# Attention weights of a chunk's source tiles are added onto a chunk-wide buffer in place of one strided sum per chunk

## The chip, the cores and the metric

One core of one Trainium2 chip runs the kernel. The time is device time in microseconds (us), the median of three runs; all array data is float32.

## The reference, cut to what matters

A graph layer with 3327 nodes of 512 features, padded by the kernel to 26 tiles of 128 nodes. `adj` is a dense 0/1 matrix.

```
h       = x @ W_sa
s_left, s_right = h @ a_sa[0, :512], h @ a_sa[0, 512:]
scores  = s_left[:, None] + s_right[None, :]
e       = where(adj != 0, exp(-leaky_relu(scores, 0.01)), 0)
attn    = e / (sum(e, axis=1) + 1e-5)          # the sum over all sources
x_a     = attn @ h
x_b     = adj @ (x @ W_gcnb) + b_gcnb
out     = layernorm(x + sigmoid(attn_a * x_a + attn_b * x_b))
```

`attn_a` and `attn_b` are sigmoid gates of `adj @ x` and `x`. The change concerns the sum over the sources only, the denominator of `attn`.

## The kernel before, in words

**Tiling.** The kernel works on one tile of 128 target nodes after the other (`t` = 0 to 25). For each it forms on TensorE z2 = adj @ x (L546, L547) and z1 = e @ x (L573 to L575), both over all 26 source tiles, and then turns and projects them with the two weight matrices (`turn` L596, `project` L608). Every float32 operand is split into a high part in the fast matmul format (fp32r) and a low rest, so one product is two or three matmuls: x_hi and x_lo against adj, and e_hi with x_hi, e_hi with x_lo, e_lo with x_hi.

**Chunks.** The 26 source tiles are taken in six chunks of 5, 4, 4, 5, 4, 4. A chunk's weights lie in a buffer `e_raw` of 128 partitions (source nodes) by n source tiles by 128 targets. ScalarE computes relu and exp into it (`weights`, L434 and L439). Then VectorE runs `parts` for the chunk, four operations over n x 128 elements: it masks with the adjacency (L746), copies the high part e_hi (L750), sums over the chunk's n source tiles (L751, a reduction whose innermost axis has a stride of 128 elements), and subtracts for the low part e_lo (L754). Only e_lo releases the chunk's matmuls on TensorE. ScalarE has two `e_raw` buffers and may start a chunk when e_lo of the chunk two before it is done.

**The denominator.** L751 writes one row block `esum[:, c, :]` (128 x 128) for each chunk. After the last chunk `join_esum` (L762) reduces the six blocks to `esum_all`, which TensorE sums over the partitions in `denominator` (L586). In the last tile the join takes the first five blocks only, and the sixth chunk's block goes to TensorE by itself (L588).

**Order of work.** All engines run in an order written out by hand (`tile` in each engine's block), with semaphores between them. In VectorE's order the work of earlier tiles stands between the chunks of tile t: the gate dot products (L674), the scaling of z2 and z1 (L786, L801), the low parts of the turned tiles (`zt_rest`, L808), bias, residual and normalisation. The first two tiles have no z2 work in their chunks: it was done in the early stage, while x was loaded. `project` of tile t - 1 stands behind chunk 4 of tile t on TensorE and waits for L808, which stands behind chunk 5 on VectorE. The last tile runs all its z2 chunks first and its z1 chunks after them.

**GpSimd** splits the two weight matrices during the first two tiles (L382 and L384: 8 copies and 8 subtractions of 128 x 512), each pair when its load has landed. The last four of these loads stand on SyncE's queue behind adjacency loads that wait for the mask (L746) of chunks 3, 4 and 5 of the first tile and of chunk 0 of the second. Later it only does small steps of the layer norm (L410).

Of the kernel before, what the change touches and what calls it, by code (L numbers as in the profile page):

```python
# [5 lines left out]
ALU = mybir.AluOpType  # L6
ACT = mybir.ActivationFunctionType
AX_X = mybir.AxisListType.X
# [30 lines left out]
def adj_resnorm_kernel(nc, x, adj_t, w_sa, w_sa_t, a_sa, w_gcnb, b_gcnb, wa, ba, wb, bb, out):  # L39
# [17 lines left out]
    NC = len(CHUNKS)  # L57
# [6 lines left out]
    with ExitStack() as ctx:  # L64
# [6 lines left out]
        def sem(name):  # L71
            return ctx.enter_context(nc.semaphore(name))
# [6 lines left out]
        width = [CHUNKS[s][1] for s in range(RING)]  # L79
# [6 lines left out]
        esum = esums[:, 0:NC, :]  # L86
        esum_all = esums[:, NC:NC + 2, :]
# [78 lines left out]
        esum_ready, esum_all_ready = sem("esum_ready"), sem("esum_all_ready")  # L166
# [13 lines left out]
        def since(eng, s, value):  # L180

            if not isinstance(value, int) or value > 0:
                eng.wait_ge(s, value)
# [23 lines left out]
        def copies_before(t, c):  # L207

            return copied(t, c) - len(GROUPS)
# [13 lines left out]
        def adj_landed(eng, base, c):  # L223

            eng.wait_ge(adj_loaded[c % RING], base + (c // RING + (0 if c % RING == 0 else 1)) * 16)

        def loads_before(t, again=True):

            return t * (NC // RING * 16) + (EARLY // RING + (NC // RING if last(t) and again else 0)) * 16

        def first(t):
            return isinstance(t, int) and t == 0
# [4 lines left out]
        def last(t):  # L237
            return isinstance(t, int) and t == LAST

        def has_older(t):  # L240

            return not isinstance(t, int) or t >= 2
# [427 lines left out]
        def _(dve):  # L670
# [59 lines left out]
            def parts(t, parity, c):  # L730

                n = CHUNKS[c][1]
                s = c % RING
                e = e_raw[c % E_RING][:, 0:n, :]
                count = t * NC + (c + 1)
                dve.wait_ge(exp_done, count)
                if first(t) and c == 0:
                    mask = first_adj
                    dve.wait_ge(first_loaded, 16)
                else:  # L740
                    mask = adj[s][:, :, :]
                    adj_landed(dve, loads_before(t), c)
                if has_older(t) and not last(t):

                    dve.wait_ge(adj_r_ready, copies_before(t, c) + 1)
                nc.vector.scalar_tensor_tensor(e, mask, 0.0, e, ALU.not_equal, ALU.mult) \  # L746
                    .then_inc(masked, 1)
                dve.wait_ge(masked, count)
                since(dve, parts_used, t * NC + (c - RING + 1))
                nc.vector.tensor_copy(e_hi[s][:, :, :], e).then_inc(e_hi_ready, 1)  # L750
                nc.vector.tensor_reduce(esum[:, c, :], e.rearrange("p j i -> p i j"), AX_X, ALU.add) \  # L751
                    .then_inc(esum_ready, 1)
                dve.wait_ge(e_hi_ready, count)
                nc.vector.tensor_tensor(e_lo[s][:, :, :], e, e_hi[s][:, :, :].bitcast(F32), ALU.subtract) \  # L754
                    .then_inc(e_lo_ready, 1)

            def join_esum(t, parity):

                n = NC - 1 if last(t) else NC
                dve.wait_ge(esum_ready, t * NC + n)  # L760
                since(dve, den_ready, t - 1)
                nc.vector.tensor_reduce(esum_all[:, parity, :], esum[:, 0:n, :].rearrange("p c i -> p i c"), AX_X,  # L762
                                        ALU.add).then_inc(esum_all_ready, 1)

            def gate_dots(t, parity):
# [84 lines left out]
            def tile(t, parity):  # L850
                for c in range(NC):
                    if not (first(t) and c == 0):
                        parts(t, parity, c)
# [28 lines left out]
                    if c == 5:  # L882
                        if not first(t):
                            zt_rest(t - 1, 1)
                            zt_rest(t - 1, 0)
                        join_esum(t, parity)
                        if has_older(t):
                            normalise(t - 2, parity)

            negate_r(len(GROUPS) - 1)  # L890
            parts(0, 0, 0)
            copy_early(dve, nc.vector.tensor_copy, EARLY - 1)
            dve.wait_ge(x_lo_shared, shared_before(TILES))
# [11 lines left out]
            for c in range(3):  # L905
                parts(LAST, 1, c)
# [5 lines left out]
            parts(LAST, 1, 4)  # L912
            scale_z2(LAST, 1)
            join_esum(LAST, 1)
            parts(LAST, 1, 5)
            add_bias(LAST - 1, 0)
# [76 lines left out]
```

## Time and profile before

| | |
|---|---|
| median of three runs | 1010.31 us (1010.2 to 1011.22) |
| profiled execution, span from first to last instruction | 1010.0 us |
| TensorE busy | 970.0 us, 96% |
| VectorE busy | 817.8 us, 81% |
| ScalarE busy | 586.9 us, 58% |
| GpSimd busy | 143.4 us, 14% |
| mean granted TensorE clock | 0.986 |

The profile gives no time of the profiled execution besides its span; the span lies 0.3 us under the median of the runs. Matmuls are pipelined: one of 512 columns is shown as 0.39 us long, and the next starts 0.23 us after it. VectorE's operations overlap likewise by some hundredths of a microsecond, so in its timeline the distance from start to start is what an operation costs its engine.

### The profile page before, as it was taken

The page shows a single profiled execution, that of the slowest core. Times are in us where ns is not written, and L with a number is a line of the kernel's source. Part 1 is how long each engine was busy: PE and PEld are TensorE (multiplying, and loading weights), DVE is VectorE, ACT ScalarE, POOL GpSimd, SP SyncE. Part 2 cuts the span into 40 slices and gives each one's busy share as a digit, 9 for nine tenths or more (in the row PEclk, how much of TensorE's full clock was granted, in tenths as well). Part 3 has the DMA queues.
Part 4 walks back from the last instruction along what each step waited for, and adds up shares of the span by engine and source line. Part 5 has one row for each costly group of instructions (what it writes and reads, how often), then busy time and mean ns, then how long its engine had stood idle before and what let it go on. Part 6 is the DMA issues. An engine that isn't in the chain of part 4 may idle for free.

```text
span 1010.0 us, 15242 instructions
## 1 busy us (share of the span) xinstructions
PE 970.0 (96%) x4358; PEld 796.7 (79%) x4358; DVE 817.8 (81%) x1474; ACT 586.9 (58%) x1691; POOL 143.4 (14%) x373
## 2 busy tenths in 40 slices
PE   6777999999999999999999999999999999999996
PEld 3556788888888888888888888888888888888885
DVE  6989979779777877977977887797797797788476
ACT  4635757566645755665665565566565566457341
POOL 5533010011011011001101101101110110110111
PEclk8889999999999999999999999999999999999999
DMA  7753211210221121121021122112102102211220
GB/s 234 217 163 105 65 49 35 78 57 22 76 67 46 43 78 45 33 78 57 21 78 57 33 66 70 52 34 78 57 21 78 57 21 78 64 41 51 79 79 21
DMA packets 36163, 67.74 MB, mean 67 GB/s; under 512 B 4400, under 2 KB 6960, under 8 KB 36144
## 3 DMA queue, kind: packets, MB, share of 16 engines
q1 hardware_dynamic: 36144, 67.52, 22.1%
q8 instruction: 8, 0.13, 0.1%
q14 instruction: 11, 0.09, 0.0%
HBM read 60.69 MB, written 6.82 MB: 67 GB/s over the span
## 4 chain that ended last, share of the span: by engine, by line
PE 85%; DVE 8%; issue 4%; DMA 1%; ACT 0%; SPq 0%; POOL 0%; DVEq 0%; POOLq 0%; ACTq 0%
PE z L546 14%; PE z L547 14%; PE z L573 14%; PE z L575 14%; PE z L574 14%; PE proj L608 13%; DVE product L674 2%; PE zt L596 2%; DVE e_raw L746 1%; DVE e_lo L754 1%; DVE e_hi L750 1%; DMA adj<-adj_t_dram 1%; DVE adj_r L220 1%; DVE esums L751 1%; DMA work<-x_dram 1%
## 5 line engine op out<-in xcount | busy, mean ns | idle before, releaser
L546 PE MATMUL z<-x_hi,adj_r 128*128 128x512 f32 x676 | 274.6, 406 | 13.4 <-DVE x_lo L692 10.8
L573 PE MATMUL z<-x_hi,e_hi 128*128 128x512 f32 x676 | 265.8, 393 | 13.6 <-DVE e_lo L754 13.4
L547 PE MATMUL z<-x_lo,adj_r 128*128 128x512 f32 x676 | 267.8, 396 | 0.0
L434 ACT ACTIVATE e_raw<-l_row,r_col 128x128 f32<-128x128 f32 x676 | 214.5, 391 | 88.5 <-DVE e_lo L754 88.3
L575 PE MATMUL z<-x_hi,e_lo 128*128 128x512 f32 x676 | 264.4, 391 | 0.0
L574 PE MATMUL z<-x_lo,e_hi 128*128 128x512 f32 x676 | 264.4, 391 | 0.0
L439 ACT ACTIVATE e_raw<-e_raw,r_neg 128x128 f32<-128x128 f32 x676 | 215.3, 391 | 5.1
L447 ACT CAST adj_r<-adj 128x640 fp32r<-128x640 f32 x144 | 93.7, 651 | 200.1 <-DMA adj<-adj_t_dram 143.0
L746 DVE SCALAR_TENSOR_TENSOR e_raw<-adj,e_raw 128x512 f32<-128x512 f32 x155 | 113.5, 732 | 115.9 <-ACT adj_r L447 109.0
L751 DVE TENSOR_REDUCE esums<-e_raw 128x128 f32<-128x640 f32 x156 | 179.4, 1150 | 0.0
L573 PEld LDWEIGHTS z<-x_hi,e_hi 128*128 128x128 f32 x676 | 127.6, 189 | 43.8 <-DVE e_lo L754 17.1
L546 PEld LDWEIGHTS z<-x_hi,adj_r 128*128 128x128 f32 x676 | 129.6, 192 | 41.0 <-issue 8.1
L547 PEld LDWEIGHTS z<-x_lo,adj_r 128*128 128x128 f32 x676 | 129.7, 192 | 25.3
L575 PEld LDWEIGHTS z<-x_hi,e_lo 128*128 128x128 f32 x676 | 127.6, 189 | 27.0
L574 PEld LDWEIGHTS z<-x_lo,e_hi 128*128 128x128 f32 x676 | 127.8, 189 | 26.4
L410 POOL TENSOR_TENSOR scratch<-stats 128x2 f32<-128x2 f32 (+1 forms) x50 | 22.4, 448 | 790.7 <-DVE stats L827 788.7
L754 DVE TENSOR_TENSOR e_lo<-e_raw,e_hi 128x640 fp32r<-128x640 f32 x156 | 114.9, 737 | 0.0
L750 DVE CAST e_hi<-e_raw 128x640 fp32r<-128x640 f32 x156 | 71.3, 457 | 24.2 <-PE z L575 19.4
L608 PE MATMUL proj<-w_hi,zt_hi 128*128 128x512 f32 x200 | 77.9, 390 | 0.2 <-DVE zt_lo L808 0.2
L608 PE MATMUL proj<-w_hi,zt_lo 128*128 128x512 f32 x200 | 77.8, 389 | 0.0
L608 PE MATMUL proj<-w_lo,zt_hi 128*128 128x512 f32 x200 | 77.8, 389 | 0.0
L463 ACT CAST zt_hi<-zt 128x512 fp32r<-128x512 f32 x52 | 28.1, 590 | 69.5 <-PE zt L596 69.5
(104 smaller groups left out, 830.4 us busy)
## 6 DMA issues: line engine op xcount, KB each, us to landing
adj<-adj_t_dram SPq DMA_DIRECT2D x108, 256.0 KB, 2.8
adj<-adj_t_dram SPq DMA_DIRECT2D x53, 320.0 KB, 3.0
out_dram<-work SPq DMA_DIRECT2D x25, 256.0 KB, 2.0
work<-x_dram SPq DMA_DIRECT2D x14, 256.0 KB, 3.6
adj<-adj_t_dram SPq DMA_DIRECT2D x16, 192.0 KB, 3.9
w_gate<-x_dram SPq DMA_DIRECT2D x12, 256.0 KB, 3.7
work<-w_sa_dram SPq DMA_DIRECT2D x4, 256.0 KB, 4.7
work<-w_gcnb_dram SPq DMA_DIRECT2D x4, 256.0 KB, 3.1
```

What stands on the lines that cost most here:

```text
L434: ins = nc.scalar.activation(e[:, k, :], l_row[:, parity, :], ACT.Relu, bias=r_col[:, j + k:j + k + 1])
L439: ins = nc.scalar.activation(e[:, k, :], e[:, k, :], ACT.Exp, scale=SLOPE - 1.0, bias=r_neg[:, j + k:j + k + 1])
L447: nc.scalar.copy(adj_r[c % RING][:, :, :], adj[c % RING][:, :, :]).then_inc(adj_r_ready, 1)
L546: nc.tensor.matmul(z2[parity][:, :], buffer[:, k, :], x_hi[:, jt, :], start=(jt == 0), stop=False)
L547: ins = nc.tensor.matmul(z2[parity][:, :], buffer[:, k, :], x_lo[:, jt, :], start=False, stop=(jt == TILES - 1))
L573: nc.tensor.matmul(z1[parity][:, :], e_hi[s][:, k, :], x_hi[:, jt, :], start=(jt == 0), stop=False)
L574: nc.tensor.matmul(z1[parity][:, :], e_hi[s][:, k, :], x_lo[:, jt, :], start=False, stop=False)
L575: ins = nc.tensor.matmul(z1[parity][:, :], e_lo[s][:, k, :], x_hi[:, jt, :], start=False, stop=(jt == TILES - 1))
L608: ins = nc.tensor.matmul(proj[:, :], a[:, h, k * P:(k + 1) * P], b[:, h, k, :], start=(h == 1 and k == 0 and a is zt_hi and b is w_hi), st ...
L746: nc.vector.scalar_tensor_tensor(e, mask, 0.0, e, ALU.not_equal, ALU.mult) \
L751: nc.vector.tensor_reduce(esum[:, c, :], e.rearrange("p j i -> p i j"), AX_X, ALU.add) \
L754: nc.vector.tensor_tensor(e_lo[s][:, :, :], e, e_hi[s][:, :, :].bitcast(F32), ALU.subtract) \
```

## The change

In `parts`, chunk 0 copies its masked weights to a buffer as wide as a chunk, `esum[:, 0:n, :]`, and each later chunk adds its weights onto it, element by element; the four-tile chunks touch the first four of its five blocks. Each addition waits for the one before it. The strided reduction is left for the sixth chunk of the last tile alone. `join_esum` reduces the five blocks of the buffer in place of the six chunk sums.

```diff
@@ parts
                 nc.vector.tensor_copy(e_hi[s][:, :, :], e).then_inc(e_hi_ready, 1)
-                nc.vector.tensor_reduce(esum[:, c, :], e.rearrange("p j i -> p i j"), AX_X, ALU.add) \
-                    .then_inc(esum_ready, 1)
+                if last(t) and c == NC - 1:
+                    nc.vector.tensor_reduce(esum[:, NC - 1, :], e.rearrange("p j i -> p i j"), AX_X, ALU.add) \
+                        .then_inc(esum_ready, 1)
+                elif c == 0:
+                    since(dve, esum_all_ready, t)
+                    nc.vector.tensor_copy(esum[:, 0:n, :], e).then_inc(esum_ready, 1)
+                else:
+                    dve.wait_ge(esum_ready, count - 1)
+                    nc.vector.tensor_tensor(esum[:, 0:n, :], esum[:, 0:n, :], e, ALU.add).then_inc(esum_ready, 1)
                 dve.wait_ge(e_hi_ready, count)
@@ join_esum
                 n = NC - 1 if last(t) else NC
                 dve.wait_ge(esum_ready, t * NC + n)
                 since(dve, den_ready, t - 1)
-                nc.vector.tensor_reduce(esum_all[:, parity, :], esum[:, 0:n, :].rearrange("p c i -> p i c"), AX_X,
+                nc.vector.tensor_reduce(esum_all[:, parity, :], esum[:, 0:max(width), :].rearrange("p c i -> p i c"), AX_X,
                                         ALU.add).then_inc(esum_all_ready, 1)
```

## Rows read from the trace of the kernel before

**Rows 1.** Busy time by stage: us, busy us (xinstructions), granted clock, DMA share, GB/s

```profile
59.70:112.20 52.50, 39.45 (x156) 29.73 (x154) 51.56 (x82) 29.67 (x95) 18.07 (x16) 0.93 0.36 111
112.20:969.20 857.00, 856.97 (x3916) 711.72 (x3916) 689.44 (x1244) 513.59 (x1492) 93.57 (x312) 1.00 0.18 55
```

**Rows 2.** What TensorE waited for from 59 to 113 us: total, times, longest

```profile
PE z L573 <- DVE e_lo L754: 12.7, 6, 4.7
```

**Rows 3.** Groups of instructions on VectorE, whole span: xcount | busy us, mean ns

```profile
L751 DVE TENSOR_REDUCE esums<-e_raw 128x128 f32<-128x512 f32 x104 | 111.5, 1072 | 0.0
L754 DVE TENSOR_TENSOR e_lo<-e_raw,e_hi 128x512 fp32r<-128x512 f32 x104 | 72.6, 698 | 0.0
L751 DVE TENSOR_REDUCE esums<-e_raw 128x128 f32<-128x640 f32 x52 | 67.9, 1306 | 0.0
L754 DVE TENSOR_TENSOR e_lo<-e_raw,e_hi 128x640 fp32r<-128x640 f32 x52 | 42.4, 815 | 0.0
L762 DVE TENSOR_REDUCE esums<-esums 128x128 f32<-128x768 f32 x25 | 38.3, 1532 | 0.0
L762 DVE TENSOR_REDUCE esums<-esums 128x128 f32<-128x640 f32 x1 | 1.3, 1298 | 0.0
```

**Rows 4.** VectorE's timeline in a middle tile: start us, us

```profile
402.84 0.49 DVE L750 CAST e_hi<-e_raw 128x640 fp32r<-128x640 f32 x1
403.25 1.32 DVE L751 TENSOR_REDUCE esums<-e_raw 128x128 f32<-128x640 f32 x1
404.48 0.83 DVE L754 TENSOR_TENSOR e_lo<-e_raw,e_hi 128x640 fp32r<-128x640 f32 x1
405.21 0.17 DVE L724 COPY held_cols<-row_cols 128x3 f32<-128x3 f32 x1
...
409.84 1.07 DVE L751 TENSOR_REDUCE esums<-e_raw 128x128 f32<-128x512 f32 x1
410.83 0.68 DVE L754 TENSOR_TENSOR e_lo<-e_raw,e_hi 128x512 fp32r<-128x512 f32 x1
411.43 0.69 DVE L746 SCALAR_TENSOR_TENSOR e_raw<-adj,e_raw 128x512 f32<-128x512 f32 x1
412.15 0.43 DVE L750 CAST e_hi<-e_raw 128x512 fp32r<-128x512 f32 x1
```

**Rows 5.** GpSimd's timeline beside the first tile's chunks

```profile
68.41 1.26 POOL L384 TENSOR_TENSOR w_lo<-work,w_hi 128x512 fp32r<-128x512 f32 x1
...
77.70 0.61 POOL L382 CAST w_hi<-work 128x512 fp32r<-128x512 f32 x1 [5.32 <-DMA work<-w_gcnb_dram]
78.39 1.29 POOL L384 TENSOR_TENSOR w_lo<-work,w_hi 128x512 fp32r<-128x512 f32 x1
...
81.43 1.35 POOL L384 TENSOR_TENSOR w_lo<-work,w_hi 128x512 fp32r<-128x512 f32 x1
```

**Rows 6.** VectorE's timeline in the same stretch

```profile
67.79 1.02 DVE L751 TENSOR_REDUCE esums<-e_raw 128x128 f32<-128x512 f32 x1
68.74 1.49 DVE L754 TENSOR_TENSOR e_lo<-e_raw,e_hi 128x512 fp32r<-128x512 f32 x1
...
77.66 1.09 DVE L751 TENSOR_REDUCE esums<-e_raw 128x128 f32<-128x512 f32 x1
...
81.55 1.09 DVE L751 TENSOR_REDUCE esums<-e_raw 128x128 f32<-128x512 f32 x1
```

**Rows 7.** TensorE's timeline where its unbroken work begins: idle time before in brackets

```profile
108.98 0.50 PE L573 MATMUL z<-x_hi,e_hi 128*128 128x512 f32 x1 [0.63 <-DVE e_lo L754]
...
112.23 0.50 PE L608 MATMUL proj<-w_hi,zt_hi 128*128 128x512 f32 x1 [0.23 <-DVE zt_lo L808]
```

**Rows 8.** TensorE's timeline in the last tile

```profile
969.92 0.50 PE L573 MATMUL z<-x_hi,e_hi 128*128 128x512 f32 x1 [0.53 <-DVE e_lo L754]
...
991.33 0.50 PE L573 MATMUL z<-x_hi,e_hi 128*128 128x512 f32 x1 [0.23 <-DVE e_lo L754]
```

**Rows 9.** VectorE's timeline in the last tile

```profile
966.57 0.82 DVE L746 SCALAR_TENSOR_TENSOR e_raw<-adj,e_raw 128x640 f32<-128x640 f32 x1 [1.44 <-DMA adj<-adj_t_dram]
```

## The prediction

> **What bounds the kernel now.** I read the stages first. From 112.20 to 969.20 us TensorE is busy 856.97 of 857.00 us at full clock, while VectorE is busy 689.44 us of it [rows 1]. In that stretch of 85% of the span TensorE's own work is the bound, and VectorE has 167 us to spare over some 24 tiles, 7 us in each. Nothing that the change saves there can move the end. In the stage before it, from 59.7 to 112.2 us, it is the other way round: VectorE is busy 51.56 of 52.50 us and TensorE 39.45 [rows 1]. The list of waits names what TensorE waits for there: L573 for e_lo, 12.7 us in 6 waits [rows 2]. These are the chunks 1 to 5 of the first tile and all six of the second, which have no z2 work to cover VectorE. The timeline of TensorE shows where the stage ends: a last wait of 0.63 us for e_lo of the second tile's chunk 4, and one of 0.23 us for L808 before the projection at 112.23 [rows 7]. From there it never stops until the last tile, where it waits 0.53 us for e_lo of chunk 0 and 0.23 us for that of chunk 5 [rows 8]. So the change is worth what it takes out of VectorE's queue between 59.7 and 112.2 us, plus up to those two waits at the end.
>
> **The price of each edit.** From start to start, the reduction of a four-tile chunk takes 0.99 us (409.84 to 410.83) and that of a five-tile chunk 1.23 us (403.25 to 404.48) [rows 4]. The trace has no element-wise addition of two plain float32 buffers, but L754 has the same shape, two operands in SBUF and one result there: 0.60 us (410.83 to 411.43) and 0.73 us (404.48 to 405.21) [rows 4]. I take these for the addition; between L754's 698 ns and the reduction's own 1072 ns [rows 3] it is nearest to L754 in kind. For the copy of chunk 0 I take L750, 0.41 us (402.84 to 403.25) [rows 4], the same elements with a conversion; at most it costs what an addition costs, which would halve its gain roughly. The savings are then 0.39 us for a chunk of four, 0.50 us for one of five, and 0.82 us for chunk 0. The join goes from six blocks to five, 1532 to 1298 ns [rows 3]: 0.23 us; in the last tile it had five already and saves nothing.
>
> The Trainium skill ("VectorE: DVE Perf Modes", the perf-mode tier table) puts `tensor_reduce` and float32 `tensor_tensor` in the same 1x tier; by that alone the swap of one for the other would save nothing. The trace disagrees for this strided reduction: 1072 against 698 ns for the same 512 elements a partition [rows 3]. From four to five tiles it grows by 234 ns, L754 by 117.
>
> **The added waits.** Each addition waits for the one a chunk earlier, and chunk 0's copy for a join that stands before it in the same queue. Both ended at least three of VectorE's operations earlier, so I take nothing for them. A wait on the operation just before costs 0.12 us: L746 to L750 takes 0.72 us from start to start (411.43 to 412.15), L754 to the next 0.60 us [rows 4]. That over the 11 chunks of the first stage would be 1.3 us, the upper bound; the lower bound is nothing, since a wait can gain nothing. Behind it in VectorE's queue stands e_lo, and TensorE waits for that.
>
> **First stage, without collisions.** First tile: chunks 1, 2, 4, 5 at 0.39 and chunk 3 at 0.50 make 2.06 us, the join 0.23. (Chunk 0's gain is lost in a wait for the adjacency of chunk 1, which does not depend on VectorE.) Second tile: 0.82 + 4 x 0.39 + 0.50 = 2.88 us. Together 5.2 us before L808.
>
> **Collisions with GpSimd.** In this stage GpSimd is busy 18.07 us [rows 1], and operations of VectorE get long beside its instructions: L754 took 1.49 us at 68.74 in place of 0.68, with GpSimd's L384 running until 69.67 [rows 5, 6]. It looks as if VectorE's operation waits until the other ends. The reduction does not: 1.02, 1.09 and 1.09 us at 67.79, 77.66 and 81.55, each beside GpSimd's work [rows 5, 6]. So in the three chunks 2, 4 and 5 of the first tile the reduction now fills the time that VectorE would wait in any case, and costs nothing. An addition has the form of L754, so it waits too, and its 0.60 us are then added to the queue. For these three chunks the gain of 3 x 0.39 becomes a loss of 3 x 0.60: 5.2 - 1.2 - 1.8 = 2.2 us. The other chunks of this stage have their reduction at times at which GpSimd stood still, and its later instructions move with VectorE, since their loads wait for the masks; so the meetings shift by parts of a microsecond, and I give this term 1.3 to 2.6 us, one meeting of 0.99 us more and one 0.39 us less.
>
> The Trainium skill ("SBUF — State Buffer", who interferes with whom) states it as a rule: a VectorE operation with two SBUF inputs contends with a GpSimd instruction that reads SBUF, the later one blocks until the first has ended, and `tensor_reduce` on this chip never contends. It speaks against this change. With that rule the stage gains the 2.2 us, without it the 5.2 us less what ScalarE holds back.
>
> **What is late next.** The projection needs e_lo of the second tile's chunk 4, twelve matmuls, and L808 behind chunk 5. e_lo of chunk 4 comes earlier by the sum without chunk 5's 0.39, so 1.8 us; its twelve matmuls began at 108.98 [rows 7], some 0.235 us apart, so they ended at 111.8 and would end at 110.0. L808's first result moves from 112.2 by 2.2 to 110.0. Both fall together: the projection starts at about 110.1 and the stage gains 2.1 us. From there TensorE's 857 us are unchanged.
>
> **Last tile.** Chunk 0's mask waits for an adjacency load (1.44 us, [rows 9]) and is not earlier relative to TensorE. Its copy saves 0.82 us, more than the 0.53 us wait [rows 8], but TensorE is still passing its last z2 matmul through until about 969.25, so the wait and 0.1 us of restart go: 0.65 us. The chunks after it give VectorE 0.39 or 0.50 us each, two of them ahead of ScalarE's exps of chunk 4, so that e_lo of chunk 5 is more than 2 us early and the second wait of 0.23 us goes as well [rows 8]. No GpSimd work lies here. The last chunk's reduction stays. Together 0.85 us; bounds 0.5 and 1.0.
>
> **Sum.** 2.1 + 0.85 = 3.0 us off the span of 1010.0, so 1007.0; the median of the runs lies 0.3 us above the span, so 1007.3 us. Its own range is 1.3 to 2.6 plus 0.5 to 1.0: 1006.7 to 1008.5.
>
> **Rivals.**
>
> *A: the additions are not held up* (they start in the gaps between GpSimd's instructions, or only other forms wait). The stage gains up to 5.2 us at L808, but e_lo of chunk 4 gives only 4.8, and ScalarE, which begins chunk 5's exps at e_lo of chunk 3, holds the first tile back by some tenths: about 4.2 us, 5.0 with the last tile: 1005.3 us. For it: TensorE is idle 12.7 us here, enough room. Against it: L754, of the same form, is held up every time [rows 6].
>
> *B: only the last tile gains.* The collisions eat the rest, or the wait of 0.12 us shows behind every chunk of the first stage (1.3 us off the 2.1), or the addition costs what the reduction costs. Then 0.85 us or a little more: 1009.2 us. For it: the gain is a small difference between 5.2 saved and 3.0 lost. Against it: the second tile's last five chunks and chunk 0's copy lie almost clear of GpSimd, and they alone hold 2.9 us.
>
> *C: slower, through GpSimd's port.* Six sums (first tile's chunks 2 to 5, second tile's 0 and 1) lie within GpSimd's work. If each were held for a copy and a subtraction in a row (0.61 + 1.29 us, [rows 5]), that is 11.4 us against 5.2, the stage loses 6.2, the last tile gains 0.85: 1015.7 us. It decides for slower from (5.2 + 0.85 + 2.0) / 6 = 1.3 us of hold for each sum. The hold at 68.74 was 1.49 - 0.68 = 0.81 us, less than one of GpSimd's subtractions [rows 5, 6], so it is improbable.
>
> **How the numbers follow.** The forecast 0.58, A 0.18, B 0.21, C 0.03. 0.2% is 2.0 us, about what a measurement tells from no change, so faster means under 1008.3. The forecast's range passes that at its upper end; I count 0.54 of its 0.58 as faster. With A that is 0.72 faster; B and the 0.04 are 0.25 same; C is 0.03 slower. The range reaches to A and into B: 1004.9 to 1009.0 us leaves out the rest of B and C.
>
> **What would show it.** In the profile after: VectorE's addition at about 700 and 815 ns where alone, over 1 us beside GpSimd in the first tile; the copy near 490 ns; VectorE's total lower by some 75 us; the first matmul of the projection near 110.1 us; TensorE's waits for e_lo before it still there but fewer; TensorE busy without a break from there, the same 857 us long; chunk 0 of the last tile starting with no wait. The forecast is wrong if the projection starts before 108.5 (A) or after 111.5 (B), if a wait for anything else appears in the long stretch, or if additions cost more than 0.1 us over L754 where GpSimd is idle.

## The result, and the profile after

The changed kernel takes 1007.87 us (median of 8 runs, 1006.99 to 1009.24), the kernel before 1010.32 us beside it (8 runs, 1009.56 to 1011.22): a ratio of 0.9978, with a 95% interval of 0.9968 to 0.9988. That is 2.2 us off by the ratio, 1.2 to 3.2 us by its interval, and 2.45 us between the medians; 3.0 were forecast. Run once more later it took 1008.13 against 1010.48 us (ratio 0.9974, 0.9965 to 0.9983).

The profiled execution's span is 1006.3 us, 3.7 under that of before. This difference is not the gain. Wherever a time comes with its span, it lies 1.8 to 2.0 us above it, and in the later runs the kernel before has a median span of 1008.4 to 1008.7 us, so the execution shown as before, with 1010.0, was one of its longer ones. My step from span to median (0.3 us) rested on two different executions. The difference of 3.0 us did not depend on it.

The stages of the kernel after, the first two to be held against [rows 1]: us, then busy us of TensorE, its weight loads, VectorE, ScalarE and GpSimd, granted clock, DMA share, GB/s.

```profile
59.70:109.90 50.20, 38.71 (x151) 29.46 (x149) 49.10 (x82) 28.74 (x92) 19.66 (x16) 0.90 0.37 116
109.90:966.80 856.90, 856.90 (x3917) 711.76 (x3917) 622.77 (x1245) 513.60 (x1495) 97.19 (x312) 1.00 0.18 55
966.80:987.70 20.90, 20.90 (x97) 17.30 (x95) 16.75 (x31) 10.78 (x37) 0.00 (x0) 1.00 0.14 45
```

VectorE does 66.7 us less in the long stretch (689.44 to 622.77) and that stretch is as long as it was: 857.00 and 856.90 us. The first stage is 2.3 us shorter, and up to chunk 5 the last tile's matmuls have no gap left. GpSimd is busy 1.6 us longer in the first stage, 18.07 to 19.66.

VectorE's groups that answer to [rows 3]: xcount | busy us, mean ns.

```profile
L759 DVE TENSOR_TENSOR esums<-esums,e_raw 128x512 f32<-128x512 f32 x103 | 72.7, 706 | 0.0
L769 DVE TENSOR_REDUCE esums<-esums 128x128 f32<-128x640 f32 x26 | 33.9, 1304 | 0.0
L759 DVE TENSOR_TENSOR esums<-esums,e_raw 128x640 f32<-128x640 f32 x26 | 21.3, 819 | 0.0
L756 DVE COPY esums<-e_raw 128x640 f32<-128x640 f32 x26 | 12.6, 486 | 0.0
```

The addition costs what L754 of the same shape did (706 and 819 ns against 698 and 815), the copy 486 ns. These means include operations that GpSimd holds (below); alone, an addition takes 0.68 us. VectorE's total fell from 817.8 to 745.3 us.

TensorE's timeline where its unbroken work begins and in the last tile, against [rows 7, 8]:

```profile
107.02 0.50 PE L573 MATMUL z<-x_hi,e_hi 128*128 128x512 f32 x1 [0.32 <-DVE e_lo L761]
...
109.90 0.49 PE L608 MATMUL proj<-w_hi,zt_hi 128*128 128x512 f32 x1
...
966.65 0.39 PE L547 MATMUL z<-x_lo,adj_r 128*128 128x512 f32 x1
966.88 0.39 PE L573 MATMUL z<-x_hi,e_hi 128*128 128x512 f32 x1
...
987.28 0.60 PE L596 MATMUL zt<-ident,work 128*128 128x128 f32 x4
987.64 0.48 PE L573 MATMUL z<-x_hi,e_hi 128*128 128x512 f32 x1
```

The projection starts at 109.90, with no wait; 110.1 was forecast. Chunk 0 of the last tile follows the last z2 matmul after 0.23 us, the usual distance, and chunk 5 has no wait before it. In the first stage (59 to 113 us) the waits for e_lo, against [rows 2], got shorter in total, but there are 8 and not, as I had expected, fewer than 6:

```profile
PE z L573 <- DVE e_lo L761: 11.5, 8, 4.0
```

Last, VectorE and then GpSimd in the first tile, against [rows 5, 6]. Two of the additions are held, at 66.50 and 81.17: each waits for the subtraction that GpSimd began 0.12 us earlier, and ends 0.55 us after it. That of chunk 4, at 77.09, has just passed; the e_lo behind it (1.10 us) and the next mask (1.78 us) are held in its place.

```profile
66.50 1.75 DVE L759 TENSOR_TENSOR esums<-esums,e_raw 128x512 f32<-128x512 f32 x1
...
77.09 0.68 DVE L759 TENSOR_TENSOR esums<-esums,e_raw 128x512 f32<-128x512 f32 x1
77.69 1.10 DVE L761 TENSOR_TENSOR e_lo<-e_raw,e_hi 128x512 fp32r<-128x512 f32 x1
78.72 1.78 DVE L746 SCALAR_TENSOR_TENSOR e_raw<-adj,e_raw 128x512 f32<-128x512 f32 x1
...
81.17 1.77 DVE L759 TENSOR_TENSOR esums<-esums,e_raw 128x512 f32<-128x512 f32 x1
```

```profile
66.38 1.32 POOL L384 TENSOR_TENSOR w_lo<-work,w_hi 128x512 fp32r<-128x512 f32 x1
...
81.05 1.34 POOL L384 TENSOR_TENSOR w_lo<-work,w_hi 128x512 fp32r<-128x512 f32 x1
```

### The profile page after: what moved, and what is told of

Its sections match the earlier page's. It is cut to its first block, busy times and chain, and to the rows that moved or that the text cites. A ratio compares the mean times of both kernels' runs of the same rounds, so it can differ in the third digit from the quotient of the medians.

```text
span 1006.3 us, 15242 instructions
## 1 busy us (share of the span) xinstructions
PE 967.9 (96%) x4358; PEld 795.9 (79%) x4358; DVE 745.3 (74%) x1474; ACT 585.6 (58%) x1691; POOL 149.4 (15%) x373
## 4 chain that ended last, share of the span: by engine, by line
PE 88%; DVE 6%; issue 3%; DMA 1%; SPq 0%; POOL 0%; ACT 0%; DVEq 0%; POOLq 0%
PE z L546 15%; PE z L547 14%; PE z L573 14%; PE z L575 14%; PE z L574 14%; PE proj L608 14%; PE zt L596 2%; DVE product L674 2%; DVE e_raw L746 1%; DVE e_lo L761 1%; DMA adj<-adj_t_dram 1%; DMA work<-x_dram 1%; DVE adj_r L220 1%; PE misc L540 1%; DVE e_hi L750 1%
## 5 line engine op out<-in xcount | busy, mean ns | idle before, releaser
L746 DVE SCALAR_TENSOR_TENSOR e_raw<-adj,e_raw 128x512 f32<-128x512 f32 x155 | 116.5, 752 | 126.9 <-ACT adj_r L447 118.8
L759 DVE TENSOR_TENSOR esums<-esums,e_raw 128x512 f32<-128x512 f32 (+1 forms) x129 | 94.0, 729 | 0.0
```

The lines of the kernel that those rows point to most:

```text
L759: nc.vector.tensor_tensor(esum[:, 0:n, :], esum[:, 0:n, :], e, ALU.add).then_inc(esum_ready, 1)
```

## The experiments

**How they are read.** The first 58 to 60 us, in which x is loaded, differ by over a microsecond between executions of one kernel. So each trace is cut at five points, and the parts compared: the mask of the first tile's chunk 1 (a), the mask of the second tile's chunk 0 (b), the first projection matmul (c), the first z1 matmul of the last tile (d), and that of its chunk 5 (e). The parts are differences of start times in each trace's timeline.

| kernel | first tile, a to b | second tile, b to c | long stretch, c to d | last tile, d to e | time, before beside it |
|---|---|---|---|---|---|
| before | 26.36 | 26.14 | 857.69 | 21.41 | 1010.32 |
| changed | 26.53 | 23.48 | 856.98 | 20.76 | 1007.87, 1010.32 |
| changed, again | 26.70 | 23.48 | 857.02 | 20.76 | 1008.13, 1010.48 |
| additions in tiles 2 to 24 only | 26.11 | 25.86 | 857.38 | 21.40 | 1010.29, 1010.21 |
| in tiles 0 and 1 only | 26.50 | 23.46 | 857.49 | 21.37 | 1008.95, 1010.21 |
| in the last tile only | 25.93 | 25.86 | 856.98 | 20.76 | 1009.25, 1010.21 |
| in all but the first | 26.00 | 23.47 | 856.96 | 20.76 | 1007.17, 1010.21 |
| in all but the first, again | 25.99 | 23.49 | 856.95 | 20.76 | 1006.97, 1010.48 |
| before, GpSimd quiet | 20.03 | 24.75 | 857.35 | 21.41 | 1007.15, 1010.60 |
| changed, GpSimd quiet | 18.19 | 22.04 | 856.98 | 20.76 | 1003.73, 1010.60 |
| e_lo ahead of the sum | 26.01 | 24.53 | 857.00 | 20.76 | 1008.03, 1010.60 |
| the same, L808 ahead of chunk 5 | 26.08 | 23.74 | 856.84 | 20.76 | 1007.10, 1010.60 |
| one chunk so, L808 ahead | 26.25 | 22.98 | 856.84 | 20.77 | 1006.52, 1010.48 |

The last part is not in the table since it does not differ: from the first matmul of chunk 5 to the end of the span it takes 18.6 to 18.7 us in every trace.

**Which tiles hold the gain.** The first four kernels choose by tile between the two forms. Their edit:

```diff
-                if last(t) and c == NC - 1:
+                if not added(t) or last(t) and c == NC - 1:
-                    nc.vector.tensor_reduce(esum[:, NC - 1, :], ...
+                    nc.vector.tensor_reduce(esum[:, c, :], ...
...
+                blocks = max(width) if added(t) else n      # in join_esum
```

Additions in tiles 2 to 24 only. Expected: 

> Additions only in tiles 2 to 24; the first two tiles and the last keep the strided reductions. Theory (TensorE's own work bounds the long stretch): VectorE's busy time falls by some 66 us, the stretch from the first projection matmul to the last tile stays at 857 us, the time stays at that of before (1010.3 us, within 0.5). Rival (a lighter VectorE also frees something in the middle tiles, so that the gain is spread): part of the 2.4 us shows here, 1 us or more under before.

Measured: 1010.29 against 1010.21 us, ratio 1.0003 (0.9994 to 1.0012). The long stretch of this kernel:

```profile
110.10:967.20 857.10, 857.01 (x3916) 711.99 (x3916) 623.29 (x1245) 512.90 (x1493) 97.14 (x312) 1.00 0.18 55
```

VectorE is busy 623.29 us of it, as in the changed kernel, and nothing is gained: TensorE's own work bounds it. The rival falls.

In tiles 0 and 1 only. Expected: 

> Additions only in tiles 0 and 1. Theory (the first stage is VectorE's): the projection starts near 109.9 us as in the changed kernel, against 112.2 before, the time is 2.3 us under before. Rival (what the changed kernel gained lies in the last tile or elsewhere): under 1 us gained. The last tile still waits for e_lo of chunks 0 and 5, 0.5 and 0.2 us.

Measured: 1008.95 us, ratio 0.9990 (0.9981 to 0.9999). From the mask of chunk 1 to the projection it takes 49.96 us, in the changed kernel 50.01, in the three traces with the old form in both tiles 52.50, 51.97 and 51.79. So the stage gains 2.1 us. The time gained 1.0 us by the ratio, with 1.9 at the edge of its interval, and 1.26 between the medians: less than the 2.3 that I expected, and by itself it does not refute the rival, which wanted under 1 us. The part does. The absolute start of 109.9 that I expected was the wrong thing to name, since the start of the stage itself moved (projection at 108.71 here).

In the last tile only. Expected: 

> Additions only in the last tile. Theory: the two waits of the last tile cost more than the 0.53 and 0.23 us that the list of waits shows, since the first matmul behind a wait also starts slower: 1.2 to 1.4 us under before, the projection at 112.2 us as before. Rival (a wait costs what is shown): 0.75 us under before.

Measured: 1009.25 us, ratio 0.9995 (0.9986 to 1.0004), 0.96 us between the medians: by the time alone unclear. By the parts it is clear. TensorE's rows of this kernel:

```profile
988.11 0.60 PE L600 MATMUL zt<-ident,work 128*128 128x128 f32 x4
988.46 0.48 PE L577 MATMUL z<-x_hi,e_hi 128*128 128x512 f32 x1
```

and of the one with additions in tiles 2 to 24 only, where the wait stands:

```profile
988.11 0.60 PE L600 MATMUL zt<-ident,work 128*128 128x128 f32 x4
988.97 0.50 PE L577 MATMUL z<-x_hi,e_hi 128*128 128x512 f32 x1 [0.26 <-DVE e_lo L765]
```

The wait shown as 0.26 us moves the matmul by 0.51 us. The rows show where the rest is: the transposes of 988.11 are drawn until 988.71, but without a wait the matmul starts at 988.46 already. Against the three traces with the old form in the last tile, the part d to e shrinks by 0.6 us and c to d by 0.4 to 0.7, together 1.0 to 1.4 us, where the lists of waits of these traces show 0.5 to 0.8. The rival (a wait costs what is shown) falls.

In all but the first tile. Expected: 

> Additions in all tiles but the first, whose six sums and join stay as before. Theory (in the first tile the additions are held up by GpSimd's weight splitting and give back what they save): the first tile takes 26.4 us on VectorE from the mask of chunk 1 to the mask of the next tile's chunk 0, against 26.5 in the changed kernel, the projection starts between 109.4 and 109.9 us, the time is that of the changed kernel or 0.2 to 0.5 us less. Rival (no such hold, an addition saves 0.39 us everywhere): the first tile gets 2.3 us longer than in the changed kernel and the projection starts near 112.0.

Measured: 1007.17 us, ratio 0.9971 (0.9961 to 0.9981). The first tile takes 26.00 us, 0.5 less than in the changed kernel. The rival wanted 28.8. So the additions gain nothing in that tile: they cost 0.5 us. The time is 0.7 us under that of the changed kernel by the medians, but against different runs of before. VectorE's two masks and the projection in this trace (the projection came at 107.68, against 109.4 to 109.9 expected, since the load stage was 1.7 us shorter here than in the trace I started from):

```profile
58.21 0.69 DVE L750 SCALAR_TENSOR_TENSOR e_raw<-adj,e_raw 128x512 f32<-128x512 f32 x1 [1.57 <-DMA adj<-adj_t_dram]
...
84.21 0.81 DVE L750 SCALAR_TENSOR_TENSOR e_raw<-adj,e_raw 128x640 f32<-128x640 f32 x1
```

```profile
107.68 0.47 PE L612 MATMUL proj<-w_hi,zt_hi 128*128 128x512 f32 x1
```

**Is it GpSimd that holds them?** Both kernels with GpSimd's splitting of the weights taken out:

```diff
+            nc.gpsimd.memset(w_hi[:, :, :, :].bitcast(F32), 0.0).then_inc(w_zero, 1)
+            nc.gpsimd.memset(w_lo[:, :, :, :].bitcast(F32), 0.0).then_inc(w_zero, 1)
...
-                nc.gpsimd.tensor_copy(w_hi[:, m, k, :], stage[n % 4]).then_inc(w_hi_ready, 1)
+                nc.gpsimd.memset(factor[:, 6:7], 0.0).then_inc(w_hi_ready, 1)
...
-                nc.gpsimd.tensor_tensor(w_lo[:, m, k, :], stage[n % 4], ...
+                nc.gpsimd.memset(factor[:, 7:8], 0.0).then_inc(w_lo_ready, 1)
```

The kernel before. Expected: 

> The kernel before with GpSimd's splitting of the weight matrices left out: w_hi and w_lo are set to zero once, ahead of the first tile's masks, and each of the 16 instructions is a write of one element a partition. The projections are therefore of zero weights; all other work stays. Theory (GpSimd's instructions hold VectorE's): the first stage gets shorter by the holds, some 5 to 7 us, the projection near 106. Rival (no holds): it stays at 112.

The changed kernel. Expected: 

> The changed kernel with the same part of GpSimd's work left out (weights zero in the projections). Theory: without holds the additions bring in the first stage what the durations say, up to 5.2 us less what ScalarE's exps hold back, so the projection starts 4.2 to 5.0 us before that of the kernel before without the splitting, and the time differs by 5 to 6 us. Rival (the first tile's additions fail to pay for another reason than GpSimd): the two differ by 2.3 us in the start of the projection and by 3 to 3.7 in time, as the two do with the splitting.

Measured: 1007.15 us (ratio to before 0.9955, 0.9938 to 0.9971) and 1003.73 us (0.9922, 0.9905 to 0.9940). The two zero fills of GpSimd delay the first masks by 5 us (in the first of these two traces VectorE's operations begun from 49.54 to 51.90 us are drawn to 57.66, and the second fill ends at 57.64), so the projection's absolute starts, 109.57 and 105.45, say little; I had not counted the fills. The parts do. The first tile falls from 26.36 to 20.03 us in the kernel before: 6.3 us of it were holds. Without them the additions gain 1.84 us in the first tile (20.03 to 18.19), where with them they lost 0.5 (means of all traces), and 2.71 us in the second. The whole stage gains 4.55 us (44.78 to 40.23) in place of 1.6 to 2.5. From the second of the two traces, the additions of chunks 2 and 5 of the first tile, which were held in the changed kernel above, and between them the mask of chunk 5:

```profile
70.10 0.68 DVE L762 TENSOR_TENSOR esums<-esums,e_raw 128x512 f32<-128x512 f32 x1
...
78.57 0.69 DVE L749 SCALAR_TENSOR_TENSOR e_raw<-adj,e_raw 128x512 f32<-128x512 f32 x1 [0.26 <-ACT e_raw L442]
...
79.64 0.68 DVE L762 TENSOR_TENSOR esums<-esums,e_raw 128x512 f32<-128x512 f32 x1
```

By the parts the rival (another reason than GpSimd) falls. Two of my expectations missed. The projection starts 4.12 us before that of the kernel before, not 4.2 to 5.0, since the first mask itself came 0.43 us later. And the times differ by 3.4 us, not 5 to 6; by time alone the rival's 3 to 3.7 would fit. These are four runs each that spread over 3 to 4 us, and the two profiled spans differ by 5.1 us (1007.0 and 1001.9), so the parts decide and the time does not. The 1.84 us are 0.45 short of the 2.29 that the first tile's edits were to save. The trace shows both causes: the mask of chunk 5 waits for ScalarE's exps, which puts it 0.95 us behind the e_lo before it and not 0.60, and from start to start the six edits give 2.21 us.

**Can more be had?** In the next two kernels, which have reductions in the first tile, e_lo is computed ahead of the sum:

```diff
+                dve.wait_ge(e_hi_ready, count)
+                nc.vector.tensor_tensor(e_lo[s][:, :, :], e, e_hi[s]..., ALU.subtract).then_inc(e_lo_ready, 1)
                 (the sum)
-                dve.wait_ge(e_hi_ready, count)
-                nc.vector.tensor_tensor(e_lo[s][:, :, :], e, e_hi[s]..., ALU.subtract).then_inc(e_lo_ready, 1)
...
-                since(act, e_lo_ready, t * NC + (c - E_RING + 1))
+                since(act, esum_ready, t * NC + (c - E_RING + 1))
```

Expected: 

> As with reductions in the first tile and additions in the others, and in every chunk e_lo is computed ahead of the sum; ScalarE then waits for the sum before it refills the buffer. Theory (VectorE's total sets the first stage, since the projection waits for the low part of the turned tile behind chunk 5): e_lo of the second tile's chunk 4 is 0.6 us earlier, but the projection starts at the same time, and the time is that of the first-tile-reduction kernel, within 0.3 us. Rival (TensorE's waits for e_lo set it): 0.6 us or more gained.

Measured: 1008.03 us, ratio 0.9974 (0.9965 to 0.9984). The time is 2.6 us under before, where the kernel with reductions in the first tile was 3.0 under, and the rival's gain of 0.6 us did not come. The second tile takes 24.53 us, 1.06 more than with e_lo behind the sum. VectorE's rows of this kernel show why:

```profile
84.76 1.12 DVE L750 SCALAR_TENSOR_TENSOR e_raw<-adj,e_raw 128x640 f32<-128x640 f32 x1
...
95.39 0.43 DVE L754 CAST e_hi<-e_raw 128x512 fp32r<-128x512 f32 x1
95.85 0.69 DVE L756 TENSOR_TENSOR e_lo<-e_raw,e_hi 128x512 fp32r<-128x512 f32 x1
96.46 0.69 DVE L766 TENSOR_TENSOR esums<-esums,e_raw 128x512 f32<-128x512 f32 x1
```

From e_hi to the next operation it is 0.46 us, since e_lo waits for e_hi; where the sum stood between them it was 0.34. Six chunks at 0.12 make 0.7 us of the 1.06. The other 0.3 us are the second tile's first mask, 1.12 us here against 0.81: this trace happened to begin it while GpSimd still worked, as that of the kernel before did (1.11). VectorE has no wait for ScalarE in this stage. So the sum also served as cover for the wait for e_hi.

The same, and the second tile computes L808 ahead of chunk 5:

```diff
+                    if c == 4 and second(t):
+                        zt_rest(0, 1)
+                        zt_rest(0, 0)
                     if c == 5:
-                        if not first(t):
+                        if not first(t) and not second(t):
```

Expected: 

> As the kernel with e_lo ahead of the sum and reductions in the first tile, and in the second tile the low parts of the turned tile 0 are computed ahead of chunk 5. Theory: now both things that the projection waits for are early, it starts when the matmuls of chunk 4 end, some 0.6 us earlier than in the changed kernel plus what the first tile's reductions give: near 108.9 to 109.3, time 0.6 to 1.0 us under the changed kernel. Rival (something later holds TensorE instead, e_lo of chunk 5): the projection starts early and the gain is lost in a wait before chunk 5's matmuls.

Measured: 1007.10 us, ratio 0.9960 (0.9947 to 0.9974). L808 ahead gives 0.79 us back (24.53 to 23.74), still 0.27 above the kernel with e_lo behind the sum; here too the first mask is held (1.12 us). No wait follows before chunk 5's matmuls, so the rival falls. The projection starts at 109.27, within what I expected, but the stage takes 49.82 us, only 0.2 to 0.4 less than in the changed kernel.

The next three ran beside each other. The changed kernel again. Expected: 

> The changed kernel as it is, beside the next two on one chip. Both theories: 2.5 to 3.5 us under before; from the mask of the first tile's chunk 1 to the projection 50.0 us.

Measured: 1008.13 us, ratio 0.9974 (0.9965 to 0.9983), stage 50.18 us; 2.35 us under before by the medians and 2.6 by the ratio, one just outside the expected 2.5 to 3.5 us and one just inside.

Reductions in the first tile again. Expected: 

> Reductions in the first tile, additions in the others, once more. Theory (the first tile's additions cost 0.4 us in all through GpSimd's holds): that stretch takes 49.5 us, the time is 0.3 to 0.6 us under the changed kernel run beside it. Rival (the 0.7 us seen between two calls was scatter): no difference, or the changed kernel ahead.

Measured: 1006.97 us, ratio 0.9968 (0.9956 to 0.9979), stage 49.48 us: 0.7 us less than the changed kernel in the stage, as in the first pair of traces (49.47 against 50.01). The medians lie 1.16 us apart, more than the 0.3 to 0.6 that I expected; the intervals of the two ratios overlap.

The new order for the second tile's chunk 4 alone, with L808 ahead of chunk 5 as before and reductions in the first tile:

```diff
+                if second(t) and c == 4:
+                    low()                       # e_lo, ahead of the sum
...
-                dve.wait_ge(e_hi_ready, count)
-                nc.vector.tensor_tensor(e_lo[s][:, :, :], ...
+                if not (second(t) and c == 4):
+                    low()
...
+                since(act, esum_ready, t * NC + (c - E_RING + 1))
```

Expected: 

> As with reductions in the first tile, and in the second tile's chunk 4 alone e_lo is computed ahead of the sum, and the turned tile's low parts ahead of chunk 5. Theory (the loss of the kernels with e_lo first everywhere came from 0.12 us behind each of the second tile's chunks and from ScalarE): only one such 0.12 us is left, the projection starts 0.4 to 0.5 us earlier than with reductions in the first tile alone, 49.0 us behind the mask of chunk 1, and the time is the lowest of all, 0.8 to 1.1 us under the changed kernel. Rival (the low parts wait for ScalarE's copies of the turned tile, and VectorE's wait there eats the gain): 49.5 us as without it.

Measured: 1006.52 us, ratio 0.9964 (0.9950 to 0.9978), the lowest median. The second tile takes 22.98 us, 0.5 less than with reductions in the first tile alone; the stage 49.23 us, where I expected 49.0 and the rival 49.5. It lies 0.25 under the fellow's 49.48, since its first tile took 0.3 us more. VectorE's rows (L758 is e_lo, L827 was L808), then TensorE's:

```profile
104.25 0.43 DVE L755 CAST e_hi<-e_raw 128x512 fp32r<-128x512 f32 x1
104.71 0.69 DVE L758 TENSOR_TENSOR e_lo<-e_raw,e_hi 128x512 fp32r<-128x512 f32 x1
105.32 0.68 DVE L771 TENSOR_TENSOR esums<-esums,e_raw 128x512 f32<-128x512 f32 x1
105.92 1.28 DVE L827 TENSOR_TENSOR zt_lo<-zt,zt_hi 128x512 fp32r<-128x512 f32 x2
```

```profile
108.31 0.39 PE L613 MATMUL proj<-w_hi,zt_hi 128*128 128x512 f32 x1
```

It is 1.6 us under the changed kernel by the medians, more than the 0.8 to 1.1 expected. That its time is under that of the kernel above (1006.97) is not shown; that it is under that of before is. The first tile's 0.3 us more is within what the eight traces with reductions there differ by (25.93 to 26.36).

## Why the prediction was right, step by step

**The bound.** TensorE's own work in the long stretch, VectorE in the stage before it: shown by the additions in tiles 2 to 24 alone (no gain, 66 us less of VectorE's time) and in tiles 0 and 1 alone.

**The prices.** Addition, copy and join cost what the nearest rows of before said, within 9 ns. The added waits cost nothing visible: e_hi to the addition takes 0.34 us, as it did to the reduction. The equal tiers that the Trainium skill gives the two operations ("VectorE: DVE Perf Modes", the perf-mode tier table) do not hold for this strided reduction (1072 against 706 ns); whether the stride is the reason was not tested. One reading of mine was wrong without effect: the six waits of [rows 2] stand before six of the eleven chunks that I named, not before all.

**First tile.** Forecast a loss of 0.7 us (2.3 saved, 3.0 given back to holds); measured 0.2 us between the two traces of before and after, and 0.5 us between the means of eight traces with reductions (26.09) and three with additions (26.58). The mechanism is shown by the quiet kernels. I had three additions held; two were. Chunk 4's began half a microsecond earlier than the reduction it replaced, escaped, and left the hold to e_lo and the next mask. That GpSimd is what holds VectorE agrees with the rule of the Trainium skill ("SBUF — State Buffer", who interferes with whom), and so does the unheld reduction, 1.0 to 1.1 us beside GpSimd's work in [rows 6].

**Second tile.** Forecast 2.9 us; measured 2.4 to 2.7 (25.86 to 26.14 against 23.48), and 2.71 without GpSimd's work. The 2.7 comes from the trace of before alone, whose first mask in this tile was held (1.11 against 0.81 us). So the edits were worth 0.2 us less than I summed, chunk 0 for one 0.74 and not 0.82, and about 0.3 us went to holds in this tile, which I had put at nothing. The first and the second tile miss in opposite directions. That their sum, 2.1 forecast, came out at 2.0 by the means (1.6 to 2.5 by single traces) is in part luck.

**Last tile.** Forecast 0.85 us, measured 1.0 to 1.4. This term was mis-sized: I took the second wait at the 0.23 us that the view shows, and removing it moved the matmul by some 0.5 us. The view's idle time begins only where the drawn length of the last pipelined matmul ends. For the first wait I had added 0.1 us of restart; in the trace of before it cost 0.85 us where I wrote 0.65, 0.71 ahead of the matmul and 0.14 behind it (the first three matmuls take 0.82 us there, 0.68 in the changed kernel).

**Sum.** The parts add up to 3.2 us of span (means of the three traces with the old form against the changed one: 2.1 in the stage, 0.5 in the long part, 0.6 in the last tile), 3.0 were forecast. The two timings of the changed kernel say 2.2 us (1.2 to 3.2) and 2.6 us (1.7 to 3.5) by ratio, 2.45 and 2.35 by the medians. Whether the 0.6 to 1.0 us between is scatter or a cost outside these parts stays open. If it is a cost, the load stage before the first cut is the place left for it: there the mask of chunk 1 comes at 59.2 us in the mean of three traces with additions in the first tile and at 58.9 in that of eight with reductions, but single traces of each kind differ by over 1 us.

Rival A (not held) is refuted in the real kernel and met in the quiet one: 4.55 us in the stage where I wrote 4.2. Rivals B and C did not come about; of the sums two had a hold, of 1.1 us (1.77 against 0.68), where C needed 1.3 us at each of six. C's six was also too many by the rows of before: beside the sums of the first tile's chunk 3 and of the second tile's chunks 0 and 1 GpSimd stood still, as I had written myself under the collisions.

## What to carry to other kernels

Find the stages in which the engine you relieve is the bound before you price a saving: here 66 of 73 us taken off VectorE were worth nothing, and two of 26 tiles and the last one's waits gave it all. A slower operation that another engine does not hold can be free beside it where its quicker replacement is not; keep the slow form where the other engine is at work. And an independent operation between a producer and its consumer hides the wait between them, so moving it away costs that wait.

## What the runs showed of the hardware

- VectorE's additions and masks (1.77 and 1.78 us against 0.68 and 0.69) and its converting copy (1.37 against 0.43, at 66.50 us in the kernel before) are held by GpSimd's copies and subtractions of 128 x 512 for up to 1.1 us each; the strided reduction of the same size, at 1.10 us at most in the first stage of any trace, is not. In the kernel before these holds made 6.3 of the first tile's 26.4 us on VectorE.
- A float32 addition with its output in place of one input takes 706 ns for 128 x 512 on average, holds included, as L754 with three separate buffers does (698).
- In both kernels without the splitting GpSimd's two zero fills of 128 x 4096 (3.51 us each, one after the other) held VectorE too: an operation begun at 50.68 us, as the first fill starts, is drawn to 57.66.
- A wait of VectorE on its own operation just before costs 0.12 us from start to start (0.46 against 0.34).
- A wait of TensorE that the view shows as 0.26 us cost 0.51 us.
